# First attention of a fused transformer kernel: projection, second query product and closing steps regrouped in the unit, rows normalised in halves

### What does this kernel compute?

```python
q, k, v = split(layernorm(x) @ c_attn_w.T + c_attn_b)        # 16 heads of 8
q_lat, k_lat, v_lat = latent(q), latent(k), latent(v)        # 8 -> 32 per head
q_lat, k_lat = rope(q_lat), rope(k_lat)
att = softmax(causal((q_lat @ wqk_w.T + wqk_b) @ k_lat.T * 32 ** -0.5))
x = x + ((att @ v_lat) @ l2o_w.T + l2o_b) @ cproj_w.T + cproj_b    # first attention
x = x + experts(layernorm(x))        # top 2 of 8 experts
x = x + second_attention(layernorm(x))
x = x + experts(layernorm(x))
```

### Which lines change?

The lists early, late and extra become second, project and close. In an even unit the second query product stands first (between the pairs of causal products) and the projection after the scores of the next unit; in an odd unit, which has no second query product, the projection stands first as before. One closing step stands in each unit after the value product, and nothing is left at the unit's end. On ScalarE, VectorE and GpSimd the order follows; the last part of the rotation on GpSimd, `end_rope`, moves into the next unit, and VectorE's swap to the end of its unit. The four normalised row tiles of a chunk are made two at a time, in two units, ahead of a closing step and not behind one. The preparation of a chunk starts earlier, its gate a unit or more later, and the last steps use several banks.

```diff
 class PlanA:
-    LATE = [None, ("turn", 1, -1), None, ("prep", 0, 1), None, ("value", 0, 1), None, ("gate_t", 0, -1)]
-    EXTRA = [("gate", 0, -2), None, ("out_t", 0, -1), None, ("out", 0, -1), None, ("turn", 0, 0), None]
-    LAST = [("gate", 0, -1), ("turn", 1, 0), ("out_t", 0, 0), ("out", 0, 0), ("gate_t", 0, 0), ("gate", 0, 0)]
+    CLOSE = [("value", 0, 1), ("turn", 1, -1), ("gate_t", 0, -2), ("gate", 0, -2), ("out_t", 0, -1), ("out", 0, -1), ("prep", 0, 2), ("turn", 0, 0)]
+    FIRST_CLOSE = [None, None, ("prep", 0, 1), None, ("value", 0, 1), None, ("prep", 0, 2), ("turn", 0, 0)]
+    LAST = [("turn", 1, 0, 7), ("gate_t", 0, -1, 0), ("gate", 0, -1, 1), ("out_t", 0, 0, 2), ("out", 0, 0, 3), ("gate_t", 0, 0, 7), ("gate", 0, 0, 0)]
...
+            self.project.append(Step("key" if u % 2 else "query", g, ahead, 7) if ahead < NCH else None)
+            self.second.append(Step("query2", g, near, 7) if u % 2 == 0 and near < NCH else None)
+            close = (self.CLOSE if c else self.FIRST_CLOSE)[u]
...
# GpSimd, attention_a
+                    if unit and plan.project[unit - 1]:
+                        end_rope(plan.project[unit - 1])
+                    if plan.project[unit]:
+                        start_rope(plan.project[unit])
+                    mask(m, unit, 0)
                     if u % 2 == 0 and unit // 2 + 1 < NCH * G:
                         key_low(unit // 2 + 1)
-                    if early:
-                        start_rope(early)
-                    mask(m, unit, 0)
-                    if early:
-                        end_rope(early)
                     mask(m, unit, 1)
...
# VectorE, attention_a
-                    if plan.late[unit]:
-                        closing(m, w, plan.late[unit], True)
-                    if u % 2 == 0 and unit // 2 + 1 < NCH * G:
+                    if plan.second[unit]:
                         query_low(unit // 2 + 1)
-                    if plan.early[unit]:
-                        swap(plan.early[unit])
-                    if plan.extra[unit]:
-                        closing(m, w, plan.extra[unit], True)
+                    if plan.close[unit]:
+                        closing(m, w, plan.close[unit], True)
...
                         statistics(m, statistics_a(unit))
+                    if plan.project[unit]:
+                        swap(plan.project[unit])
...
# ScalarE, attention_a
                     copy_max(unit)
-                    if plan.early[unit]:
-                        step(plan.early[unit])
+                    if plan.second[unit]:
+                        step(plan.second[unit])
+                    if plan.project[unit]:
+                        step(plan.project[unit])
+                    if unit % G == 1 and unit // G:
+                        copy_o(m, unit // G - 1)
+                    exponent(m, unit, 0)
                     if u % 2 == 0 and unit // 2 + 1 < NCH * G:
                         key_high(unit // 2 + 1)
-                    exponent(m, unit, 0)
-                    if unit and unit % G == 0:
-                        copy_o(m, unit // G - 1)
-                    if plan.late[unit]:
-                        step(plan.late[unit])
+                    if normal_a(unit):
+                        chunk, nth, tiles = normal_a(unit)
+                        normal("a", chunk, nth, 0 if tiles[0] else c - 1, tiles)
+                    if plan.close[unit]:
+                        step(plan.close[unit])
                     exponent(m, unit, 1)
-                    if plan.extra[unit]:
-                        step(plan.extra[unit])
-                    if normal_a(unit):
-                        normal("a", *normal_a(unit), c - 1)
...
# TensorE, attention_a
                     if unit + 1 < end:
                         causal((2, 3))
-                    if plan.early[unit]:
-                        step(plan.early[unit])
+                    first, then = plan.second[unit], plan.project[unit]
+                    if first:
+                        step(first)
+                    elif then:
+                        step(then)
                     if unit + 1 < end:
                         pe.wait_ge(m["mt_copied"], unit + 1)
                         causal((0, 1))
                         scores(unit + 1)
+                    if first and then:
+                        step(then)
                     turned_scores(unit, 0)
                     if unit:
                         value_product(unit - 1)
-                    if plan.late[unit]:
-                        step(plan.late[unit])
+                    if plan.close[unit]:
+                        step(plan.close[unit])
                     turned_scores(unit, 1)
-                    if plan.extra[unit]:
-                        step(plan.extra[unit])
```

More of the change, by code:

```diff
@@ L141 @@
     FIRST = [("prep", 0, 7), ("query", 0, 6), ("key", 0, 5), ("value", 0, 4), ("query", 1, 7), ("key", 1, 6), ("query2", 0, 5)]
-    LATE = [None, ("turn", 1, -1), None, ("prep", 0, 1), None, ("value", 0, 1), None, ("gate_t", 0, -1)]
-    EXTRA = [("gate", 0, -2), None, ("out_t", 0, -1), None, ("out", 0, -1), None, ("turn", 0, 0), None]
-    LAST = [("gate", 0, -1), ("turn", 1, 0), ("out_t", 0, 0), ("out", 0, 0), ("gate_t", 0, 0), ("gate", 0, 0)]
+    CLOSE = [("value", 0, 1), ("turn", 1, -1), ("gate_t", 0, -2), ("gate", 0, -2), ("out_t", 0, -1), ("out", 0, -1), ("prep", 0, 2), ("turn", 0, 0)]
+    FIRST_CLOSE = [None, None, ("prep", 0, 1), None, ("value", 0, 1), None, ("prep", 0, 2), ("turn", 0, 0)]
+    LAST = [("turn", 1, 0, 7), ("gate_t", 0, -1, 0), ("gate", 0, -1, 1), ("out_t", 0, 0, 2), ("out", 0, 0, 3), ("gate_t", 0, 0, 7), ("gate", 0, 0, 0)]
     def __init__(self):
         self.prologue = [Step(k, g, 0, bank) for k, g, bank in self.FIRST]
-        self.early, self.late, self.extra = [], [], []
+        self.project, self.second, self.close = [], [], []
         for unit in range(NCH * UNITS):
@@ L151, in __init__ @@
             ahead, g = divmod(unit // 2 + 2, G)
-            self.early.append(Step("key" if u % 2 else "query", g, ahead, 7) if ahead < NCH else None)
+            self.project.append(Step("key" if u % 2 else "query", g, ahead, 7) if ahead < NCH else None)
             near, g = divmod(unit // 2 + 1, G)
[L154 to L163, removed]
+            self.second.append(Step("query2", g, near, 7) if u % 2 == 0 and near < NCH else None)
+            close = (self.CLOSE if c else self.FIRST_CLOSE)[u]
+            self.close.append(Step(close[0], close[1], c + close[2], 7) if close and 0 <= c + close[2] < NCH else None)
+        self.epilogue = [Step(k, g, NCH - 1 + dc, bank) for k, g, dc, bank in self.LAST]
+        in_cycles = itertools.chain(*zip(self.second, self.project, self.close))
         self.steps = [*self.prologue, *(s for s in in_cycles if s), *self.epilogue]
@@ L173, in statistics_a @@
     c, u = divmod(unit, UNITS)
-    if u == 1 and c + 1 < NCH:
-        return c + 1
-    return c - 1 if u == 5 and c else None
+    if u == 2:
+        return c + 2 if c + 2 < NCH else None
+    if u == 6:
+        return c - 1 if c else None
+    return 1 if unit == 0 else None
 def normal_a(unit):
     c, u = divmod(unit, UNITS)
-    if u == 2 and c + 1 < NCH:
-        return c + 1, norm_no(c + 1)
-    return (c - 1, gate_norm_no(c - 1)) if u == 6 and c else None
+    if unit == 1:
+        return 1, norm_b(1), range(CT)
+    if u in (3, 5):
+        return (c + 2, norm_b(c + 2), range(u - 3, u - 1)) if c + 2 < NCH else None
+    if u == 7:
+        return (c - 1, gate_norm_b(c - 1), range(0, 2)) if c else None
+    return (c - 2, gate_norm_b(c - 2), range(2, 4)) if u == 1 and c > 1 else None
 class Plan:
@@ L283, in hot_tiles @@
             do(t, k, 2 * t + k)
[L286 to L293, removed]
 PEEL = 7
@@ L509, in keep @@
                     sp.dma_start(normed_tiles[:, bass.ds(c * CT, CT), :], xn[:, :, :]).then_inc(kept[n], 16)
[L511 to L518, removed]
+                for c in range(NCH):
+                    keep(c, gate_norm_b(c))
                 sp.wait_ge(attended[n], 1)
@@ L599, in attention_a @@
                     c, u = divmod(unit, UNITS)
-                    early = plan.early[unit]
+                    if unit and plan.project[unit - 1]:
[3 more added lines that the diff above has]
+                    mask(m, unit, 0)
                     if u % 2 == 0 and unit // 2 + 1 < NCH * G:
                         key_low(unit // 2 + 1)
-                    if early:
-                        start_rope(early)
-                    mask(m, unit, 0)
-                    if early:
-                        end_rope(early)
                     mask(m, unit, 1)
-                    if unit + 1 < NCH * UNITS and normal_a(unit + 1):
+                    if statistics_a(unit) is not None:
                         root(m, normal_a(unit + 1)[1])
                     if u == 7:
-                        add_bias(m, w, c, norm_no(c))
```

(14 more changed lines are left out.)

### What did one profiled run look like?

One profiled execution on the slowest core, in us unless ns is written; L12 is line 12 of the kernel. 1 busy time (PEld: TensorE's weight loads), 2 busy tenths in 40 slices (PEclk: granted clock), 3 DMA queues, 4 the chain that ended last, 5 costly groups with the idle time before them and its releaser, 6 DMA issues.

```text
span 1484.0 us, 31294 instructions
## 1 busy us (share of the span) xinstructions
PE 1136.2 (77%) x11163; PEld 883.0 (60%) x11164; DVE 786.6 (53%) x1878; ACT 660.1 (44%) x1214; POOL 858.6 (58%) x1173
## 2 busy tenths in 40 slices
PE   2699988889989895569993578889899836999500
PEld 1566666666666664469992345556565525999500
DVE  3553655556455553835551466666566465555322
ACT  0253555645455552035552456666676301555300
POOL 0465676666566651655534687766766328555276
PEclk8596999999789995579997689998899655999855
DMA  8000000000000000022230000000000000223222
GB/s 213 1 2 1 2 9 9 2 9 2 8 2 9 9 2 29 0 54 77 76 61 29 22 19 23 21 10 15 23 8 9 8 22 23 67 78 76 48 82 74
DMA packets 56245, 45.69 MB, mean 31 GB/s; under 512 B 13570, under 2 KB 48258, under 8 KB 56130
## 3 DMA queue, kind: packets, MB, share of 16 engines
q1 hardware_dynamic: 39378, 22.44, 5.3%
q0 software_dynamic: 9088, 18.63, 5.2%
q10 hardware_dynamic: 7664, 3.04, 0.9%
HBM read 27.57 MB, written 16.52 MB: 30 GB/s over the span
## 4 chain that ended last, share of the span: by engine, by line
PE 55%; DVE 18%; POOL 9%; ACT 7%; issue 5%; DMA 3%; another core or an unknown queue 1%; ACTq 1%; DVEq 0%; POOLq 0%
PE PS L1617 9%; PE PS L1400 6%; PE PS L1331 5%; POOL got L657 5%; PE PS L1333 4%; PE PS L1332 4%; PE PS L1382 3%; PE PS L1441 3%; PE PS L1413 2%; PE PS L1429 2%; DVE swapped L873 2%; DVE M L854 2%; DVE swapped L875 2%; DMA b_cols<-in_L_ffn_b_dram 2%; ACT xn L1116 2%
## 5 line engine op out<-in xcount | busy, mean ns | idle before, releaser
L1130 ACT ACTIVATE PT<-PS 128x768 f32<-128x768 f32 x256 | 206.7, 807 | 215.1 <-PE PS L1451 122.4
L553 POOL TENSOR_SCALAR_AFFINE_SELECT PT<-PT 128x256 f32<-128x256 f32 x512 | 203.5, 421 | 146.3 <-ACT PT L1130 144.9
L686 POOL DMA_INDIRECT xg<-normed,source x156 | 150.4, 964 | 117.1 <-PE PS L1595 80.2
L853 DVE TENSOR_REDUCE M<-PS 128x4 f32<-128x512 f32 x128 | 88.6, 692 | 222.1 <-PE PS L1429 126.3
L657 POOL DMA_INDIRECT got<-expert_rows,slot_of x128 | 122.2, 955 | 80.6 <-DMA expert_rows<-y_rows 46.3
L1257 ACT ACTIVATE hid<-PS,b_cols 128x256 f32<-128x256 f32 x312 | 122.3, 475 | 97.3 <-PE PS L1333 75.5
L1617 PE MATMUL PS<-W,hid 128*128 x1248 | 156.2, 279 | 3.9 <-ACT hid L1257 3.8
L854 DVE TENSOR_REDUCE M<-PS 128x4 f32<-128x1024 f32 x128 | 155.6, 1216 | 0.0
L1617 PEld LDWEIGHTS PS<-W,hid 128*128 128x128 f32 x1248 | 149.6, 195 | 5.3 <-issue 5.3
L1382 PE MATMUL PS<-causal_b,ident_b 128*128 128x256 bf16 x512 | 110.4, 302 | 46.5 <-DVE q_aug L916 28.8
L1400 PE MATMUL PS<-PT,v_aug 128*32 128x256 f32 (+1 forms) x2048 | 122.6, 362 | 16.9 <-POOL PT L553 15.8
(11 more groups left out here) (263 smaller groups left out, 3001.5 us busy)
## 6 DMA issues: line engine op xcount, KB each, us to landing
expert_rows<-y_rows SPq DMA_DIRECT2D x78, 128.0 KB
normed<-xn SPq DMA_DIRECT2D x16, 256.0 KB, 2.3
xg<-normed,source POOLq DMA_INDIRECT x156
W<-in_L_ffn_w_dram SPq DMA_DIRECT2D x1, 2048.0 KB, 16.1
got<-expert_rows,slot_of POOLq DMA_INDIRECT x128, 2.5
out_dram<-X SPq DMA_DIRECT2D x8, 256.0 KB
b_rows<-in_L_ffn_b_dram SPq DMA_DIRECT2D x2, 512.0 KB, 3.6
X<-in_L_attn_a_x_dram ACTq DMA_DIRECT2D x2, 256.0 KB, 4.2
```

What stands on the lines that cost most here:

```text
L553: ins = nc.gpsimd.affine_select(out=diagonal, in_=diagonal, pattern=[[0, 2], [1, P]], compare_op=ALU.is_ge, fill=0.0, base=0, channel_mult ...
L686: nc.gpsimd.indirect_dma_start(out=xg[:, i % 4, b_, :], out_offset=None, in_=normed, in_offset=bass.IndirectOffsetOnAxis(ap=source[:, k:k ...
L1130: s.activation(PT[:, unit % 2, 2 * pair:2 * pair + 2, :], PS[:, 4:6, 0:3 * P], ACT.Exp).then_inc(m["exp_done"], 1)
```

### How fast was the old version?

| | |
|---|---|
| median of the timed runs | 1518.62 us (1502.09 to 1525.6) |
| the profiled execution | 1487.59 us, its span 1484.0 us |
| TensorE busy in the span | 1136.2 us (77%) |
| GpSimd, VectorE, ScalarE busy | 858.6, 786.6, 660.1 us |
| mean granted clock of TensorE | 0.833 of full |

### Faster or slower?

| | before | after |
|---|---|---|
| median of ten runs each | 1497.46 us (1490.07 to 1525.6) | 1402.34 us (1393.4 to 1417.82) |
| the profiled execution | 1487.59 us, span 1484.0 us | 1402.29 us, span 1398.6 us |
| TensorE busy in the span | 1136.2 us (77%) | 1097.7 us (78%) |
| mean granted clock | 0.833 | 0.854 |

What follows compares the result with a forecast made beforehand. The prediction took TensorE to set the pace of the first attention. Its terms, -36 - 4 - 10 + 6 = -44 us from 1518.6 us, gave 1475 us, between 1442 and 1505.

Steps and rivals of the forecast that it cites:

- the clock term: First attention: with fewer TensorE pauses, about half of 20 us lost to lower clock returns, 10 us; the least certain term.
- The projection's waiting for the shared bank: Projection at a unit's start, waiting for evictions from bank 7: nearly all of 36.2 us should go, counted as 36.
- The normalisation: ScalarE's four normalisations at a unit's end, part of the 8.1 us copied-maxima wait: halves placed earlier save about 4 us.
- New waits and a longer end: Reordered queues and an epilogue with a second gate: claimed to add 6 us.
- The strongest way to the other side: Later swap and rotation's end make scores wait 1 us in each of 32 unit pairs, no clock gain: some 1525 us.

### Why was the prediction right in kind and too small?

The main cause of the 95 us: TensorE, which sets the pace of the first attention, no longer pauses for the PSUM bank that all preparing and closing steps share. Its idle time in the stage fell from 50.0 to 2.6 us, 36.2 us of it at the projection that wanted this bank, and its granted clock rose from 0.92 to 0.99, which shortened the same products by another 32.6 us: 80 us together for 5349 and 5348 products. With the new placement of the steps alone, put into the kernel before, the time went from 1492.51 to 1440.05 us; with the closing step of even units put back at the unit's end (and VectorE's swap ahead of it), the changed kernel went from 1402.34 to 1451.84 us.

The step of the prediction that failed is the size of the clock term: 10 us were forecast, and 32.6 us of busy time went with the clock. The waits had the right place and were put too low, at 36 + 4 - 6 = 34 us where 47.4 us of idle time went. Together these are 36 of the 51 us that the forecast change of 44 us fell short of the 95. Of the rest, 5.4 us of the profiled difference lie outside the two stages compared, and 9.9 us come from the profiled execution before, which at 1487.59 us was that much under its median.

- **The clock, "about half of these 20 us back".** Two windows were read, with losses of 12.0 and 8.4 us, where the stage as a whole ran at 0.92, which is 0.08 x 480 = 38 us; and nearly all came back, not half. That pauses cause the loss was tested: with 12 products that nothing reads put into each odd unit's pause, the kernel before went from 1492.51 to 1453.95 us while still waiting 19.8 us for the bank, and its stage clock from 0.92 to 0.98. The Trainium skill, in "TensorE: Matmul & The Clock Gate", section "Part 1: The HAM clock gate", says that the slowed clock is the default and that activity lifts it; these runs agree in direction (0.92, 0.98 with the pauses filled, 0.99 with them removed).
- **The projection's waiting for the shared bank, "nearly all of the 36.2 us should go".** Right: 0.0 us are left, and 0.8 us with the placement alone. The reason given holds as well: each step now has other products between itself and the next user of the bank. What the prediction did not see is that the wait was mostly VectorE's queue and not the eviction: around 204 us in the kernel before, the gate's eviction took 0.18 us and began 1.4 us after its products, behind the query's remainder and the swap.
- **The normalisation, "halves placed earlier should save about 4".** Too small. The wait for the copied maxima fell by 6.9 us, from 8.1 to 1.2, and the halves were worth more than that. With the normalisation alone put back whole behind the unit, TensorE waited 15.1 us for the copied maxima and the kernel took 1426.82 us, 24 us more. Before the change only 8.1 us of this wait showed, because other waits covered it; with the placement alone it grew to 17.2 us. So the size of a wait in the old trace need not be what it takes once its neighbour is gone.
- **New waits and a longer end, "I put these at 6 us".** Little of this came. The waits named over the whole stage and its end sum to 7.1 us after the change, and only 1.8 us of them stand between 80 and 480 us; the idle time before the value product, which the prediction left out, fell from 7.1 to 1.7 us. From the end of the compared windows to the experts' first transposition, a landmark in the work behind this stage, the changed kernel took 78.0 us and the kernel before 75.2, so the longer end cost some 3 us.
- **The strongest way to the other side**, scores waiting for keys because the swap and the rotation's end come later, did not appear. GpSimd's wait for the swapped queries fell from 57.1 to 0.5 us over the stage, and the turned scores waited 0.6 us once for a key's remainder.
- **The second query product in front of the projection** was named in the change but had no term. With the two exchanged back the kernel took 1398.28 us: it is worth nothing by itself.
- **The base.** The forecast of 1475 us was counted from a median of 1518.6 us of three runs; ten runs gave 1497.46. From that base the same sum would have read 1453 us, still 51 us too slow.

What stays open. With the new placement and the normalised rows made in halves, both put into the kernel before, the time was 1426.18 us; the last 24 us belong to the rest of the change together (rotation's end in the next unit, preparation two chunks ahead, later gates). The trace shows 7.3 us of waiting for normalised rows and 5.2 us for masks there, and the experts' first transposition at 575.0 us, against 558.0 in the changed kernel, so 17 of the 24 us arise up to there; the parts were not run one by one. And the clock's loss does not follow the sum of the pauses: 16.4 us of idle time in 400 with the normalisation whole at the unit's end left the clock at 0.99, while 50 us in 480 brought 0.92. Nor do idle time and lower clock coincide: the kernel before ran at 0.50 from 130 to 140 us and the changed kernel at 0.96 from 200 to 240 us, both with TensorE busy throughout. What sets off a single half-clock stretch is not shown. In the profiled executions 77.2 of the 85.4 us of difference had arisen by the experts' first transposition; the other 8.2 us lie behind it, in code that was not changed, and are not put down to the change.

### What carries over to other kernels?

Where many small steps share one PSUM bank, look at what the evicting engine has queued ahead of the eviction and put other products between two users of the bank; here the place in the queue (1.4 us) cost more than the eviction itself (0.18 us). Price TensorE's pauses twice, by the wait and by the clock, and read the clock over the whole stage (0.92 here) and not from its two worst windows. Give the clock a wide range: removing 47.4 us of idle time brought 32.6 us of busy time back, while 13.8 us of added idle time left the stage's clock at 0.99. When a wait is taken away, the one that hid behind it can grow (8.1 to 17.2 us here); look for it by name.

### What did the hardware show that was not expected?

VectorE's query remainder took 1487 ns in the changed kernel and 778 ns before, for the same tile. Groups of VectorE, first before (80 to 560 us), then after (80 to 480 us):

```profile
L881 DVE TENSOR_TENSOR q_l<-q_w,q_h 128x512 fp32r<-128x512 f32 x30 | 23.4, 778 | 74.0 <-ACT q_h L1157 74.0
```

```profile
L866 DVE TENSOR_TENSOR q_l<-q_w,q_h 128x512 fp32r<-128x512 f32 x30 | 44.6, 1487 | 0.0
```

In the changed kernel's timeline it runs beside GpSimd's multiplication and masks, and these masks are slow too:

```profile
206.37 1.28 POOL L559 TENSOR_TENSOR straight<-whole,C 128x512 f32<-128x512 f32 x1 [2.93 <-ACT whole L1133]
206.46 1.73 DVE L866 TENSOR_TENSOR q_l<-q_w,q_h 128x512 fp32r<-128x512 f32 x1
207.60 1.22 POOL L539 TENSOR_SCALAR_AFFINE_SELECT PT<-PT 128x256 f32<-128x256 f32 x2
...
213.69 0.76 POOL L539 TENSOR_SCALAR_AFFINE_SELECT PT<-PT 128x256 f32<-128x256 f32 x2
```

A pair of masks took 1.22 us here and 0.76 us where VectorE did none of this. That the two engines slow each other is what this coincidence suggests; no run was made for it alone. With the second query product back behind the scores the remainder took 814 ns, and the kernel's time was nearly the same (1398.28 against 1402.34 us): VectorE was busy 290.50 of 400 us, so the slower instructions cost nothing that could be measured here.
